# First batch of a conditioned gated-FFN kernel: load order, raw buffers and order of two products

**Profiler page.** How to read it: one execution, slowest core, us unless ns; L and a number is a source line. 1 busy time by engine, 2 the same in 40 slices (tenths; PEclk the granted TensorE clock), 3 DMA queues, 4 the chain that set the end, 5 groups by cost and what they waited for, 6 DMA issues and landing times.

```text
span 306.5 us, 6632 instructions
## 1 busy us (share of the span) xinstructions
PE 298.1 (97%) x2452; PEld 297.0 (97%) x2452; DVE 212.1 (69%) x398; ACT 172.0 (56%) x278; POOL 15.0 (5%) x30
## 2 busy tenths in 40 slices
PE   5999999899999999999999999999999999999996
PEld 5899999899999999999999999999999999999996
DVE  2568873898377874698657884769746986478635
ACT  4657643884358733676247742597345862477431
POOL 0000001000110001000020000100010000200010
PEclk9799999999999999999999999999999999999999
DMA  6596258882545515354163525356053641310001
GB/s 183 174 341 202 71 171 254 230 268 77 147 95 156 186 29 143 89 184 137 46 159 111 195 70 144 78 156 199 21 150 86 191 138 34 103 36 0 2 1 34
DMA packets 46879, 39.02 MB, mean 127 GB/s; under 512 B 15252, under 2 KB 38164, under 8 KB 46868
## 3 DMA queue, kind: packets, MB, share of 16 engines
q1 hardware_dynamic: 46180, 38.29, 41.8%
q10 hardware_dynamic: 688, 0.59, 0.7%
HBM read 34.93 MB, written 3.93 MB: 127 GB/s over the span
## 4 chain that ended last, share of the span: by engine, by line
PE 88%; DMA 5%; DVE 2%; ACT 1%; SPq 1%; issue 1%; POOL 0%; DVEq 0%; ACTq 0%
PE up_gate L675 29%; PE up_lin L675 28%; PE down L685 20%; PE spare L685 7%; PE front L646 3%; DMA hT_blocks<-h_spill 1%; DMA h_spill<-h_blocks 1%; DMA T_sb<-in_L_cond_T_dram 1%; PE down L749 1%; SPq L295 0%; DVE wo_split L532 0%; DVE wi_split L532 0%; DMA steps_sb<-in_itok_B_dram 0%; ACT g0T_sb L443 0%; PE up_lin L724 0%
## 5 line engine op out<-in xcount | busy, mean ns | idle before, releaser
L675 PE MATMUL up_gate<-hT_split,wi_split 128*128 128x256 f32 x768 | 103.0, 284 | 2.4 <-DVE prod L552 1.2
L675 PE MATMUL up_lin<-hT_split,wi_split 128*128 128x256 f32 x768 | 102.6, 283 | 0.0
L675 PEld LDWEIGHTS up_gate<-hT_split,wi_split 128*128 128x128 f32 x768 | 96.7, 192 | 3.0 <-issue 1.5
L675 PEld LDWEIGHTS up_lin<-hT_split,wi_split 128*128 128x128 f32 x768 | 96.8, 192 | 0.0
L685 PE MATMUL down<-wo_split,prod_split 128*128 128x256 f32 x576 | 70.4, 283 | 0.0
L552 DVE TENSOR_TENSOR prod<-up_lin,prod 128x512 f32<-128x512 f32 x64 | 44.2, 690 | 37.8 <-PE up_lin L675 30.4
L685 PEld LDWEIGHTS down<-wo_split,prod_split 128*128 128x128 f32 x576 | 69.7, 192 | 0.0
L428 ACT ACTIVATE prod<-up_gate 128x512 f32<-128x512 f32 x64 | 38.3, 598 | 55.3 <-PE up_gate L675 49.5
L418 ACT CAST prod_split<-prod 128x512 fp32r<-128x512 f32 x64 | 39.2, 613 | 9.0 <-DVE prod L552 9.0
L539 DVE TENSOR_TENSOR prod_split<-prod,prod_split 128x512 fp32r<-128x512 f32 x64 | 43.7, 683 | 0.7
L532 DVE TENSOR_TENSOR wi_split<-raw,wi_split 128x1024 fp32r<-128x1024 f32 x34 | 41.2, 1213 | 1.4 <-ACT wi_split L413 1.2
(11 more groups left out here) (68 smaller groups left out, 134.6 us busy)
## 6 DMA issues: line engine op xcount, KB each, us to landing
raw<-in_L_cond_Wi_dram SPq DMA_DIRECT2D x32, 512.0 KB, 4.0
raw<-in_L_cond_Wo_dram SPq DMA_DIRECT2D x16, 512.0 KB, 4.2
out_dram<-out_sb SPq DMA_DIRECT2D x16, 128.0 KB, 1.7
x_sb<-in_x_dram SPq DMA_DIRECT2D x7, 256.0 KB, 2.9
h_spill<-h_blocks SPq DMA_DIRECT2D x28, 64.0 KB, 1.8
hT_blocks<-h_spill SPq DMA_DIRECT2D x7, 256.0 KB, 2.9
T_blocks<-in_L_cond_T_dram SPq DMA_DIRECT2D x48, 32.0 KB, 2.3
raw<-in_L_cond_sWi_dram SPq DMA_DIRECT2D x2, 512.0 KB, 7.7
```

The source lines that it names most:

```text
L675: last = nc.tensor.matmul(bank[:, j, :], wi_split[m][:, net, l, c, f * P:(f + 1) * P], hT_split[:, r, c, :], start=i == 0, stop=i == len(t ...
```

**Timings so far.**

| what | value |
|---|---|
| time, median of 3 | 307.45 us (306.66 to 309.26) |
| profiled execution, its own time | 308.49 us |
| profiled execution, span | 306.5 us |
| PE busy | 298.1 us, 97% |
| DVE busy | 212.1 us, 69% |
| ACT busy | 172.0 us, 56% |
| granted TensorE clock, 0 to 10 us / 10 to 15 us / 15 to 50 us | 0.87 / 0.92 / 1.00 |
| first up tile starts / batch 1's first up tile starts | 12.03 us / 51.49 us |

**Reference program.**

```python
h = x + einsum('bij,bjk->bik', T[itok_B_1_98 - 1], x)
share  = (gelu(h @ sWi0) * (h @ sWi1)) @ sWo                       # 256 -> 1024 -> 256
expert = (gelu(h @ Wi0[label]) * (h @ Wi1[label])) @ Wo[label]     # label = itok_B_0_2
gate_in = concatenate([expert[:, 0], share[:, 0]], axis=-1)
w = softmax(relu(gate_in @ g0) @ g1)
out = h + expert * w[:, 0] + share * w[:, 1]
```

**Modification.** It touches batch 0 and what leads to it. The first quarter of the shared Wi0 is issued from SyncE behind the two halves of T instead of from ScalarE ahead of them, and its high and low halves are made behind those of T. The raw buffers of sets 0 and 1 are dealt out anew (`ring_place`), so that a piece waits for another piece's split than before, and the splits of batch 0 stand ahead of other tiles. Both products for h's rows come right behind the one for transposed h, ahead of up tile 0. The down chunks of batch 0 take the order of the other batches (shared 0, expert 0, shared 1, expert 1), batch 1's hT is split behind the gate rows, and in SyncE's queue the swap of batch 1's h stands behind two pieces of set 2 instead of one.

```diff
     WI_HALF0, WI_HALF1, WO = (0, 1), (2, 3), (4, 5)
+    LOAD_ORDER = ([(0, k) for k in range(4)] + [(1, k) for k in range(4)] + [(n, k) for n in range(2) for k in WO]
+                  + [(2, k) for k in range(PIECES)])
...
         g0_landed, g1_landed = sem("g0_landed"), sem("g1_landed")
+        shared_landed = [sem(f"shared{k}_landed") for k in range(PIECES)]
         raw_landed = [sem(f"raw{k}_landed") for k in range(PIECES)]
...
-        def raw_view(k):
+        def ring_place(n, k):
+            if not isinstance(n, int) or n > 1:
+                return k
+            return ((0, 1, 2, 3, 2, 3), (4, 5, 0, 1, 4, 5))[n][k]
+        def ring_user(n, k):
+            if isinstance(n, int) and n <= 2:
+                for earlier in reversed(LOAD_ORDER[:LOAD_ORDER.index((n, k))]):
+                    if ring_place(*earlier) == ring_place(n, k):
+                        return earlier
+                return None
+            return n - 1, k
+        def raw_view(n, k):
             a = FPH if k in WO else DC
-            return raw[k][:, :].rearrange("p (a n) -> p a n", a=a)
+            return raw[ring_place(n, k)][:, :].rearrange("p (a n) -> p a n", a=a)
...
-        def pieces_before(kind, b):
+        def pieces_before(kind, b, last):
...
             if kind == "first":
-                return {0: [(0, 2)], 1: [(0, 3)], 2: [(1, 0)], 3: [(1, 1)], 4: [(1, 2)], 5: [(1, 3)], 6: [(0, 4)],
-                        7: [(0, 5)], TILES: [(1, 4), (1, 5)]}
+                table = {1: [(0, 2), (0, 3)], 2: [(1, 0)], 3: [(1, 1)], 4: [(1, 2)], 5: [(1, 3)], 6: [(0, 4)],
+                         7: [(0, 5), (1, 4)]}
+                table[last] = table.get(last, []) + [(1, 5)]
+                return table
             return {t: [(b + 1, k)] for t, k in ((0, 0), (1, 1), (2, 2), (3, 3), (4, 4), (6, 5))}
...
             src = (sWi0, sWi1)[m]
-            eng.dma_start(quarter(raw_view(m), q),
+            eng.dma_start(quarter(raw_view(0, m), q),
                           src[:, q * HALF // 2:(q + 1) * HALF // 2].rearrange("(c p) n -> p c n", p=P)
-                          ).then_inc((first_landed, raw_landed)[q][m], 16)
+                          ).then_inc((first_landed, shared_landed)[q][m], 16)
...
-                wait(sp, piece_split[k], n)
+                user = ring_user(n, k)
+                if user is not None:
+                    sp.wait_ge(piece_split[user[1]], user[0] + 1)
                 if is_shared(n):
...
                     src = src[:, h * HALF:(h + 1) * HALF].rearrange("(c p) n -> p c n", p=P)
-                sp.dma_start(raw_view(k), src).then_inc(raw_landed[k], 16)
+                sp.dma_start(raw_view(n, k), src).then_inc((shared_landed if is_shared(n) else raw_landed)[k], 16)
...
             load_T0()
-            load_first(sp, 0, 1)
-            for m in range(2):
-                load_first(sp, 1, m)
+            for q in range(2):
+                for m in range(2):
+                    load_first(sp, q, m)
             for k in WI_HALF1:
...
             sp.dma_start(g1_sb[:, :, :], g1.rearrange("(c p) n -> p c n", p=P)).then_inc(g1_landed, 16)
-            for k in WO:
-                load_piece(0, k)
-            for k in WO:
-                load_piece(1, k, label)
+            for n in range(2):
+                for k in WO:
+                    load_piece(n, k, label)
...
-            load_batch(0, 0)
+            load_batch(0, 1)
             with sp.Fori(1, B - 2) as b:
...
             def piece_hi(n, k):
-                act.wait_ge(raw_landed[k], 16 * (n + 1))
+                if is_shared(n):
+                    act.wait_ge(shared_landed[k], 16)
+                else:
+                    act.wait_ge(raw_landed[k], 16 * n)
...
                     act.wait_ge(lin_ready, TILES * (n - 2) + TPN + (k // 2 + 1) * TPN // 2)
-                nc.scalar.copy(piece_dst(is_shared(n), k, HI), raw_view(k)).then_inc(hi_done[k], 1)
+                nc.scalar.copy(piece_dst(is_shared(n), k, HI), raw_view(n, k)).then_inc(hi_done[k], 1)
...
             def batch(kind, b):
-                sets = pieces_before(kind, b)
+                sets = pieces_before(kind, b, TILES - 1)
                 for t in range(TILES):
...
-                act.wait_ge(down_shared_ready, SC * (b + 1) if kind == "first" else SC * b + 1)
+                act.wait_ge(down_shared_ready, SC * b + 1)
                 nc.scalar.copy(gate_half(gate_row, SHARED), down_bank(SHARED, 0)[0:1, :]).then_inc(row_done, 1)
-                if kind == "first":
-                    hT_hi(b + 1)
                 act.wait_ge(down_ready[0], b + 1)
                 nc.scalar.copy(gate_half(gate_row, EXPERT), down_bank(EXPERT, 0)[0:1, :]).then_inc(row_done, 1)
-                if kind == "middle":
+                if kind != "last":
                     hT_hi(b + 1)
...
             act.dma_start(ident, eye).then_inc(ident_landed, 16)
-            load_first(act, 0, 0)
             act.wait_ge(ones_made, 1)
...
             def first_hi(q, m):
-                act.wait_ge((first_landed, raw_landed)[q][m], 16)
-                nc.scalar.copy(quarter(piece_dst(True, m, HI), q), quarter(raw_view(m), q)
+                act.wait_ge((first_landed, shared_landed)[q][m], 16)
+                nc.scalar.copy(quarter(piece_dst(True, m, HI), q), quarter(raw_view(0, m), q)
                                ).then_inc((first_hi_done, hi_done)[q][m], 1)
...
             x_hi(0)
-            first_hi(0, 0)
             for r in range(SC):
...
                 nc.scalar.copy(tT_split[:, HI, r, :], turned0[r][:, 0, :]).then_inc(of_half(r, tT_hi_done), 1)
+            first_hi(0, 0)
             for kc in range(DC):
...
                 dve.wait_ge(hi_done[k], n + 1)
-                nc.vector.tensor_tensor(piece_dst(is_shared(n), k, LO), raw_view(k),
+                nc.vector.tensor_tensor(piece_dst(is_shared(n), k, LO), raw_view(n, k),
                                         f32(piece_dst(is_shared(n), k, HI)), ALU.subtract).then_inc(piece_split[k], 1)
...
             def batch(kind, b):
-                sets = pieces_before(kind, b)
+                sets = pieces_before(kind, b, TILES)
                 for t in range(TILES):
...
                                                        ).then_inc(z_done, 1)
-                    if kind == "first" and net == SHARED:
-                        hT_lo(b + 1)
                 dve.wait_ge(z_done, 2 * DC * (b + 1))
...
                                                ).then_inc(l_terms_done, 1)
-                if kind == "middle":
+                if kind != "last":
                     hT_lo(b + 1)
...
                 dve.wait_ge((first_hi_done, hi_done)[q][m], 1)
-                nc.vector.tensor_tensor(quarter(piece_dst(True, m, LO), q), quarter(raw_view(m), q),
+                nc.vector.tensor_tensor(quarter(piece_dst(True, m, LO), q), quarter(raw_view(0, m), q),
                                         f32(quarter(piece_dst(True, m, HI), q)), ALU.subtract
...
             x_lo(0)
-            first_lo(0, 0)
             for r in range(SC):
...
                                         ALU.subtract).then_inc(of_half(r, tT_lo_done), 1)
+            first_lo(0, 0)
             for kc in range(DC):
...
                     up_tile(kind, b, t)
-                    if t < SC and kind == "first":
-                        h_rows0_product(t)
                     if t == TURN_T.get(kind) and kind == "first":
...
                 down_chunk(kind, 0, SHARED).then_inc(down_shared_ready, 1)
-                if kind == "first":
-                    down_chunk(kind, 1, SHARED).then_inc(down_shared_ready, 1)
                 pe.wait_ge(prod_lo_done, TILES * (b + 1))
...
                 down_chunk(kind, 0, EXPERT).then_inc(down_ready[0], 1)
-                if kind != "first":
-                    pe.wait_ge(final_done[1], b)
-                    pe.wait_ge(row_done, 2 * b + 1)
-                    down_chunk(kind, 1, SHARED).then_inc(down_shared_ready, 1)
+                wait(pe, final_done[1], b)
+                pe.wait_ge(row_done, 2 * b + 1)
+                down_chunk(kind, 1, SHARED).then_inc(down_shared_ready, 1)
                 down_chunk(kind, 1, EXPERT).then_inc(down_ready[1], 1)
...
             hT_product()
+            for r in range(SC):
+                h_rows0_product(r)
             over_batches(pe, batch)
```

**Predicted.** TensorE was taken as the bound, busy 298.1 of 306.5 us, so only waits could be won: 0.7 + 0.7 + 0.5 + 1.2 - 0.5 = 2.6 us, giving 304.9 us, range 303.6 to 306.6 us.

**After the run.** The kernel now needs 1.2% less time.

The changed kernel takes 303.25 us (median of 4, 303.20 to 303.76), the kernel before took 307.06 us beside it (median of 4, 306.45 to 309.26). The ratio is 0.9875, 95% interval 0.9833 to 0.9917, so it is faster by 0.8 to 1.7%. The profiled span went from 306.5 to 301.9 us, which overstates the gain: the profiled execution of the kernel before took 308.49 us by its own time, 1.4 us above that kernel's median. Of the 1.65 us between forecast and result, 0.4 us come from the kernel before, which took 307.06 us here and 307.45 us where the forecast was made.

A forecast was written before the change was run, and what follows sets the result against it.

The forecast's parts named there:

- the fourth term: Third up tile of batch 1: with expert chunk 0 done second, the gate finishes before batch 1, removing a 1.2 us wait.
- T's term: Head, T's second half: with the weight quarter behind T, 0.7 us of TensorE's 0.9 us wait is won.
- batch 1's h landing earlier: Batch 1's first tile: pieces of two weight sets land earlier, so its 0.5 us wait for hT goes.
- the wait of expert chunk 0: Batch 0, after shared chunk 0: low half of the last product is ready 0.5 us late, costing 0.5 us.
- The rows of h in the wait for transposed h: Batch 0: products of h's rows fill TensorE's wait for the split of transposed h, gaining 0.7 us.

**Why the prediction was right in direction and wrong in size and in one cause.**

The forecast was 2.6 us from four removed waits and one new one, and the kernel gained 3.8 us (interval 2.5 to 5.1 us by the ratio, which just holds 2.6). The step that failed is the fourth term, 1.2 us put down to a new order of the down products; next to it T's term was too small, and what happens to TensorE's rate at the head was left out. Term by term:

**The main cause, which the forecast had half under the wrong name.** It gave 0.5 us to batch 1's h landing earlier, because the last weight pieces no longer share the DMA engines with it. That was right. It gave 1.2 us to the new order of batch 0's down chunks (expert chunk 0 as the second, so that the gate is through before batch 1 begins). That was wrong: both waits come from the same late h. In the kernel before, the last two weight pieces of set 1 waited for the shared Wo pieces to leave their buffers and were issued from 34.57 us on, with the next piece at 39.34 us, just ahead of the store and load back of batch 1's h in SyncE's queue. The chain that ended last in that kernel goes through them (start, us, what; in between, the rest of the gate's chain):

```profile
38.20 0.38 SPq L289
...
39.34 0.37 SPq L289
...
41.21 4.24 DMA h_spill<-h_blocks
...
45.47 4.51 DMA hT_blocks<-h_spill
...
50.01 0.62 ACT hT_split L404
50.62 0.27 ACT gate_row L454
...
56.85 1.22 DVE wi_split L532
```

The late h did not only hold up TensorE for 0.5 us. ScalarE stood at it until 50.0 us, and the expert's gate row, whose chunk was done at 47.96 us, was behind it in ScalarE's order. So gate, softmax, outputs and the split of the next piece on VectorE all came later, and with them the product that up tile 2 of batch 1 waits for: 1.2 us. In the changed kernel store and load back take 1.8 and 2.8 us instead of 4.1 and 4.5 us, and h is there at 43.6 us. (With these loads unmoved the stores were slow in every kernel, the load back only in some: last section.)

Three kernels show it. With the raw buffers dealt out anew and nothing else, so that the pieces load early, both waits went and the kernel took 305.68 us against 307.69 us, 2.0 us less (1.2 to 3.0). With the buffers left alone and only the split of batch 1's h moved behind both gate rows, the wait of 1.2 us went too, and the kernel took 305.88 us against 307.69 us, 1.8 us less (0.6 to 2.6), more than the wait itself; in its profile h also came earlier than at 50 us, by 47.5 us, which took part of the lateness away. In both the gate row was copied 0.20 us after its chunk was done, instead of 2.57 us. The change does both, and they remove the same wait, so these two gains do not add up. With the whole change but the old order of down chunks, gate rows and h's split, the wait did not come back, and the time was 302.82 us; there the gate's exponential ran at 48.51 us, after batch 1 had begun at 47.47 us. So what the forecast asked for, a gate that is through before batch 1 begins, was not needed. That its 1.2 us came in all the same, by another way, was luck. The new order of the chunks alone, with h late, was not run.

**The new order of the down chunks costs time here.** The forecast priced the wait of expert chunk 0 at 0.5 us and set 1.2 us against it. The wait is 0.24 us, and with h early nothing stood against it: with the old order put back the kernel was 0.4 us faster (302.82 us, 302.36 to 302.88, against 303.25 us, 303.20 to 303.76, in separate series). In that execution up tile 2 of batch 0 did not wait either, so not all of the 0.4 us must be the order's.

**T.** The forecast was 0.7 us, taken from x's 2.8 us for twice the bytes. With the quarter behind T alone, the kernel took 305.74 us against 306.85 us: 1.1 us (0.6 to 1.7), so the term was probably too small, though it lies inside that interval. T's second half was turned at 5.97 us instead of 7.42 us: a load of 128 KB lands in 2.3 us and not in the 2.8 us of x. The forecast also counted only the wait of 0.9 us for the second half and left out the 1.4 us for the first. The Trainium skill, "DMA: Bandwidth & Descriptors", section "Issuing engines are not separate DMA queues", says that transfers started by ScalarE and SyncE run on the same 16 DMA engines and interleave. The trace agrees: with the quarter on ScalarE's queue T's halves on SyncE's took 3.5 us, with it behind them 2.3 us.

**The rate of TensorE, which the forecast left out.** In the profile of before TensorE is idle for 1.4 and 0.9 us ahead of T's halves, then its granted clock is 0.69, 0.50, 0.50 and 0.61 in the four microseconds from 7 to 11 us (0.50 is 1.2 of 2.4 GHz), and the product for transposed h takes 2.54 us; in the changed kernel it takes 1.68 us. With more filling matmuls ahead of T and the loads untouched it took 1.67 us, and the kernel 305.36 us against 306.85 us, 1.5 us less (0.8 to 2.5), part of it behind the head. So filling the gaps pays, and the rate is the likely reason. What sets the rate in a given execution stays open: with the old head and only the buffers dealt out anew, TensorE was idle for 0.7 and 1.0 us and the product took 1.67 us; with the old head and only h's split moved, it was idle for 0.85 us ahead of T's first half and not at all ahead of the second, and the product took 2.40 us. The Trainium skill, "TensorE: Matmul & The Clock Gate", Part 1, has it that the throttled state is the default and that activity releases it. The kernel with the filled gaps agrees; the other two just named do not follow the length of the gaps.

One profile misleads here. The kernel before ranges over 3.6 us in both series of the experiments (20 and 19 executions). The five kernels with the quarter behind T or the gaps filled (the changed one, its two variants with one part put back, and the two with one of these alone) range over 0.5 to 1.0 us each, in 4 to 10; the two that kept the old head range over 2.0 and 2.5 us in 10. So most of the spread goes with the head. That it is the clock is not shown: its mean was 0.993 or 0.994 in 9 of the 39 executions of the kernel before, with times from 306.23 to 308.93 us, and 0.999 or 1.000 in the rest, with times from 304.81 to 309.61 us, and a mean of 1.000 can still hide a lower rate at the start (last section).

**The rows of h in the wait for transposed h.** The forecast was 0.7 us. With the two products put back behind up tiles 0 and 1 of the changed kernel, the wait of 0.7 us returned, the wait of 0.4 us for the third shared piece went, and the kernel took 303.82 us, 0.6 us more than the changed kernel in its own series. Whether the filling is worth 0.2 to 0.3 us, as the two waits leave it, or the full 0.7 us stays open.

**The sum.** Buffers 2.0, quarter 1.1, rows 0.2 to 0.6, down order -0.4: 2.9 to 3.3 us of 3.8 us. Each part has an interval of about 1 us or more, or was compared across series, so this fits and proves no single term. Against the forecast T has 0.4 us more (its landing and the rate together), the two waits of batch 1 have 2.0 instead of 1.7 us, and the cost of the new order is 0.4 instead of 0.5 us, though its wait is half as long as forecast. The rest cannot be told from the spread of the kernel before.

**What to carry to other kernels.**

When an engine that works in order waits for a DMA, look at what stands behind it: a late transfer that costs TensorE 0.5 us at the first place cost it another 1.2 us two tiles later, and the profile put that down to a multiply on VectorE. Before giving a wait to the order of the work, follow its releaser back to the first thing that came late; then either move the bulk loads away from the small transfer on the path, or move the unrelated work ahead of the wait. Here either one alone removed the second wait. Where a kernel's own time spreads by over 1%, price terms by several executions and not by the one that was profiled.

**What the runs showed of the hardware.**

- The granted clock in the rows can read 1.00 while matmuls run at the lower rate. In the kernel with only batch 1's h split moved, the windows (PE busy, count of matmuls, granted clock, DMA share, GB/s) have, from 8 to 9 us:

```profile
8.00:9.00 1.00, 1.00 (x7) 1.00 0.48 118
```

and the changed kernel, same view:

```profile
8.00:9.00 1.00, 1.00 (x10) 1.00 0.86 234
```

and the kernel before:

```profile
8.00:9.00 1.00, 1.00 (x7) 0.50 0.60 171
```

The first one starts as few matmuls in that microsecond as the kernel before. Its 12 matmuls for transposed h took 2.40 us at a clock shown as 1.00, as against 2.54 us in the kernel before with 0.50 shown and 1.68 us in the changed one. So at the start of a kernel the length of like matmuls is the safer gauge. The Trainium skill, "TensorE: Matmul & The Clock Gate", Part 1, warns that such clock records were seen to be unreliable on trn2, which this row bears out.

- Small stores suffered from bulk loads around them: the four stores of 64 KB had a median of 4.1 to 4.4 us in the four kernels that issue 512 KB pieces just ahead of them (before, quarter alone, gaps filled, h's split moved) and of 1.8 us in the four that load these pieces earlier. The load back of 256 KB did so less surely: 4.5, 4.3, 3.1 and 2.8 us in the first four, 2.8 us in each of the others.
